# Node phases of a four-layer graph network: block-diagonal maps, normalising on ScalarE, another order of the work within a round, and zero products

**Trace summary.** The page is one execution under the profiler, slowest core; times in us unless marked ns, Lnnn a source line. Parts: engine busy times, 40 slices in busy tenths (PEclk is TensorE's granted clock), DMA queues, the critical chain, the costliest instruction groups (busy, mean ns, idle before and its releaser), DMA issues. The chain is left out here.

```text
span 21888.1 us, 415797 instructions
## 1 busy us (share of the span) xinstructions
PE 17114.5 (78%) x95469; PEld 13028.7 (60%) x95469; DVE 18794.3 (86%) x44437; ACT 8992.1 (41%) x19801; POOL 14537.7 (66%) x15378
## 2 busy tenths in 40 slices
PE   4799977888888888888666655677777777777767
PEld 2555566666666666666455555555555555555555
DVE  8788867999999999999777776688888888888878
ACT  0344412444444444444145553244444444444432
POOL 0577766666666666666477776677777777777754
PEclk9999977999999999999877777888888888888889
DMA  0599943222222222222268885322222222222222
GB/s 31 165 263 265 264 121 77 74 74 74 76 75 76 74 76 74 74 75 74 60 194 243 243 238 147 73 78 79 79 78 79 78 79 78 78 78 78 79 65 54
DMA packets 2001301, 2375.43 MB, mean 109 GB/s; under 512 B 265764, under 2 KB 1534472, under 8 KB 2000808
## 3 DMA queue, kind: packets, MB, share of 16 engines
q1 hardware_dynamic: 1480616, 1333.99, 19.4%
q0 software_dynamic: 520576, 1040.31, 19.1%
HBM read 1578.50 MB, written 794.75 MB: 108 GB/s over the span
## 5 line engine op out<-in xcount | busy, mean ns | idle before, releaser
L1053 POOL DMA_INDIRECT edge_row<-table_src,edge_idx x3136 | 3255.3, 1038 | 1431.4 <-issue 814.1
L623 POOL DMA_INDIRECT edge_row<-table_src,setup_src_cols x3136 | 3412.7, 1088 | 956.5 <-issue 856.9
L1053 POOL DMA_INDIRECT edge_row<-table_dst,edge_idx x3136 | 3199.3, 1020 | 955.3 <-issue 949.6
L670 PE MATMUL edge_ps_a<-edge_msg,edge_same 128*128 128x384 f32 (+1 forms) x6272 | 1980.9, 446 | 1053.8 <-DVE edge_msg L793 779.3
L1063 POOL TENSOR_TENSOR edge_m<-edge_row 128x640 f32<-128x640 f32 x784 | 1438.6, 1835 | 1267.2 <-DVE edge_x L1489 1258.6
L670 PEld LDWEIGHTS edge_ps_a<-edge_msg,edge_same 128*128 128x128 f32 x6272 | 1196.6, 223 | 1696.5 <-issue 986.6
L1213 PE MATMUL edge_ps_v<-edge_w_v,edge_x2t 128*128 128x64 f32 x6272 | 1251.7, 282 | 356.3 <-DVE edge_msg L1537 356.1
L699 ACT COPY edge_out<-edge_ps_a 128x384 f32<-128x384 f32 (+1 forms) x2352 | 1052.4, 462 | 921.6 <-PE edge_ps_a L670 916.8
L1185 PE MATMUL edge_ps_s<-setup_ident,edge_es 36*128 36x36 f32 (+1 forms) x3136 | 373.4, 246 | 1313.9 <-ACT edge_es L1308 1313.9
L1286 ACT COPY edge_x1t<-edge_ring 96x512 f32<-96x512 f32 x784 | 456.4, 582 | 2272.3 <-PE edge_ring L1105 2272.3
L1107 PE MATMUL edge_ring<-setup_ident,edge_x 128*128 128x128 f32 x6272 | 1235.1, 336 | 173.4 <-ACT edge_x1t L1286 172.7
(11 more groups left out here) (386 smaller groups left out, 51143.1 us busy)
## 6 DMA issues: line engine op xcount, KB each, us to landing
edge_dst_b<-in_dst_rows SPq DMA_DIRECT2D x1568, 256.0 KB, 3.6
edge_rows<-edge_out SPq DMA_DIRECT2D x784, 384.0 KB
edge_rows<-edge_out SPq DMA_DIRECT2D x392, 352.0 KB, 4.0
edge_rows<-edge_out SPq DMA_DIRECT2D x392, 336.0 KB, 4.0
edge_rows<-edge_out SPq DMA_DIRECT2D x392, 320.0 KB, 3.8
edge_feat<-in_ea_rows SPq DMA_DIRECT2D x392, 130.0 KB
edge_row<-table_src,setup_src_cols POOLq DMA_INDIRECT x3136, 4.7
edge_row<-table_src,edge_idx POOLq DMA_INDIRECT x3136
```

Of the source, the lines that this page charges most:

```text
L623: pool.indirect_dma_start(row[:, p, g, :], None, e.tsrc[layer], bass.IndirectOffsetOnAxis(ap=e.src[:, t:t + 1], axis=0))\
L670: mm = nc.tensor.matmul(ps_a[:, bank, 0:MW], same[:, b, g], msg[:, b, g], start=True, stop=True)
L1053: pool.indirect_dma_start(row[:, b, k, g, :], None, table, bass.IndirectOffsetOnAxis(ap=idx[:, b, k, g:g + 1], axis=0))\
```

**Old kernel.**

- time, median of 3: 21911.78 us (21902.64 to 21948.04)
- the profiled execution's own time: 21889.78 us
- its span: 21888.1 us
- PE busy in the span: 17114.5 us (78%)
- VectorE (DVE) busy: 18794.3 us (86%)
- ScalarE (ACT) busy: 8992.1 us (41%)
- GpSimd (POOL) busy: 14537.7 us (66%)
- granted TensorE clock, mean: 0.888 of full speed

**Computes.**

```python
h = jnp.maximum(_layernorm(x, axis=-1), 0.0)
x = x + _L0_gnn_ref(h, ...)
h = jnp.maximum(_layernorm(x, axis=-1), 0.0)
x = x + _L1_gnn_ref(h, ...)
h = jnp.maximum(_layernorm(x, axis=-1), 0.0)
x = x + _L2_gnn_ref(h, ...)
h = jnp.maximum(_layernorm(x, axis=-1), 0.0)
x = x + _L3_gnn_ref(h, ...)
```

```python
s, v = _eq_ln(node_input, ln1_w0, ln1_b0, ln1_w1)
src_s = s @ msrc_ws
src_v = jnp.einsum('nud,uk->nkd', v, msrc_wv)
dst_s = s @ mdst_ws + mdst_bs
dst_v = jnp.einsum('nud,uk->nkd', v, mdst_wv)
...
ps, pv = _eq_lin(ns, nv, proj_ws, proj_bs, proj_wv)
x = node_input + _merge(ps, pv)
s2, v2 = _eq_ln(x, ln2_w0, ln2_b0, ln2_w1)
fs, fv = _eq_lin(s2, v2, f1_ws, f1_bs, f1_wv)
fs = fs * a0
fv = fv * a0[:, :, None]
sc = jax.nn.silu(fs[:, :M0])
fv = fv * jax.nn.sigmoid(fs[:, M0:])[:, :, None]
os_, ov = _eq_lin(sc, fv, f2_ws, f2_bs, f2_wv)
return x + _merge(os_ * a0, ov * a0[:, :, None])
```

**Change tried.** Only `node_phase` and its helper that lists weight loads are touched. Weights are packed so that each 128-row block of the turned features is multiplied by its own columns only, without rows of zeros to add to; biases ride on a row of ones of the second block, on the copy out of PSUM, or on a final add, where they had products of their own. ScalarE applies scale and shift of every normalisation (`hidden`, `norm`, `norm2`), the node attribute on evictions, and most copies of PSUM into tables; GpSimd makes the shift after the power. On PE the transposes stand first in a round and the maps after them. The fetches of GpSimd read their indices in place, go into four buffers instead of two, and stand last in its round, which is unrolled. Joining phases end each round of PE with products of zeros by zeros, 128x128 by 128x512, into a bank that nothing reads: four in one round, one in each of the next three. The diff, cut:

```diff
...
-def block_loads(big, cols, ws, wv):
-
-    c = cols
-    return [(big[0:64, 0, c:c + 64], ws), (big[64:96, 0, c + 64:c + 96], wv),
-            (big[96:128, 0, c + 96:c + 128], wv), (big[0:32, 1, c + 128:c + 160], wv)]
+def block_loads(main, second, col, at, ws, wv):
+
+    return [(main[0:64, col:col + 64], ws), (main[64:96, col + 64:col + 96], wv),
...
+    OW = TW if layer in (0, 2) else 2 * W
+    M1, M2 = (416, 128) if layer == 2 else (256, 64)
     parts = [(i, min(HW, DW - HW * i)) for i in range(-(-DW // HW))]
     nfetch = len(parts) + 1
+    RB = 4
...
-            idx = tmp("idx", [P, 2, 2], I32)
-            r_last = tmp("r_last", [P, 2, DW])
-            r_carry = tmp("r_carry", [P, 2, DW])
-            tot = tmp("tot", [P, DW])
-            joined = tmp("joined", [P, W])
-            tot_t = tmp("tot_t", [P, 512])
+            r_last = tmp("r_last", [P, RB, DW])
+            r_carry = tmp("r_carry", [P, RB, DW])
+            tot = tmp("tot", [P, 2, DW])
+            tot_t = tmp("tot_t", [P, 2, 512 if prev == 0 else 2 * P])
...
-        lag_h = lag_x + 1
-        lag_t = lag_h + 1 if inner else lag_h
...
+        lag_n = lag_x + 1
+        lag_h = lag_n + 1
+        lag_t = lag_h + 2 if inner else lag_h
...
-            def fetch(r, b, n):
-                if not early(r):
-                    wait(pool, J, r - 2, "tot")
-                    pool.wait_ge(joined_in[b], 16 * nfetch * n)
+            def fetch(r):
+                p, k = r % RB, r // RB
+                if k:
+                    wait(pool, J, r - RB, "tot")
+                    pool.wait_ge(joined_in[p], 16 * nfetch * k)
                     pool.nop(nofuse=True)
-                nc.gpsimd.tensor_copy(idx[:, b, 0:1], e.last[:, bass.ds(r, 1)]).then_inc(KJ.sem, 1)
-                nc.gpsimd.tensor_copy(idx[:, b, 1:2], e.carry[:, bass.ds(r, 1)]).then_inc(KJ.sem, 1)
-                wait(pool, KJ, r, "idx2")
-                pool.nop(nofuse=True)
...
+            def scales(steps, r, mean, var, out, shift, read):
+
+                if r >= 2:
+                    wait(pool, *read)
+                pool.tensor_tensor(out, var, e.mhalf[:, 0:var.shape[1]], ALU.pow).then_inc(steps.sem, 1)
+                wait(pool, steps, r, "rs")
+                pool.tensor_scalar(shift, mean, out[:, 0:1], -1.0, ALU.mult, ALU.mult).then_inc(steps.sem, 1)
+
+            for i in range(-1, NT + lag_h):
+                r = i - lag_h
+                if inner and 0 <= r < NT:
+                    wait(pool, OB, r, "sq")
+                    scales(KI, r, mvi[:, 0:1], mvi[:, 1:3], rsi[:, r % 2], nbi[:, r % 2], (AN, r - 2, "v"))
+                r = i - lag_x
+                if ffn and 0 <= r < NT:
+                    wait(pool, X, r, "sq")
+                    scales(K2, r, mv2[:, 0:1], mv2[:, 1:3], rs2[:, r % 2], nb2[:, r % 2], (AN2, r - 2, "v"))
+                if opens and 0 <= r < NT:
+                    wait(pool, OA, r, "ve")
+                    scales(KO, r, mv[:, 0:1], mv[:, 1:2], rs[:, r % 2], nb[:, r % 2], (AH, r - 2, "h"))
+                if join and i + 1 < NT:
+                    fetch(i + 1)
...
+                elif ffn:
+                    mm(ps_j[:, 0:W], tot_t[:, b, P:2 * P], wj2[:, :], start=True, stop=False)
+                    t = mm(ps_j[:, 0:P], tot_t[:, b, 0:P], wj1[:, :], start=False, stop=True)
...
+                mm(ps_f[:, 0:384], n2_t[:, P:2 * P], wf1b[:, :], start=True, stop=False)
+                mm(ps_f[:, 0:320], n2_t[:, 0:P], wf1a[:, :], start=False, stop=True).then_inc(PF1.sem, 1)
...
-                for o, c0, cw in ((0, 0, TW), (1, TW, W)):
-                    nc.tensor.matmul(ps_o[:, o, 0:cw], h_t[:, b, 0:P], wo[:, 0, c0:c0 + cw], start=True, stop=False)
-                    mm = nc.tensor.matmul(ps_o[:, o, 0:cw], h_t[:, b, P:2 * P], wo[:, 1, c0:c0 + cw],
-                                          start=False, stop=not inner)
-                    if inner:
-                        mm = nc.tensor.matmul(ps_o[:, o, 0:cw], e.ones[:, :], brow[:, c0:c0 + cw],
-                                              start=False, stop=True)
...
-            rounds(pe, ([(join_maps, lag_x)] if join else []) + ([(tables, lag_t + 1)] if opens else []) +
-                   ([(ffn2, lag_x + 4), (ffn1, lag_x + 2)] if ffn else []) +
-                   ([(turn_tot, lag_s)] if join else []) + ([(turn_h, lag_t)] if opens else []) +
-                   ([(turn_f1, lag_x + 3), (turn_n2, lag_x + 1)] if ffn else []), NT)
...
+                mm(ps_o[:, b, 0, 0:M1], h_t[:, b, 0:P], wo1[:, :], start=True, stop=True)
+                second = ps_o[:, b, 1, 0:M2] if layer == 2 else ps_o[:, b, 0, M1:M1 + M2]
+                mm(second, h_t[:, b, P:2 * P], wo2[:, :], start=True, stop=True).then_inc(PO.sem, 1)
...
+            def warm(r, p, k):
+
+                for _ in range(4 if p == 0 else 1):
+                    mm(ps_k[:, :], zeros[:, 0:P], zeros[:, :], start=True, stop=True)
+
+            rounds(pe, ([(turn_tot, lag_s)] if join else []) + ([(turn_h, lag_t)] if opens else []) +
+                   ([(turn_f1, lag_x + 4), (turn_n2, lag_x + 2)] if ffn else []) +
+                   ([(join_maps, lag_x)] if join else []) + ([(tables, lag_t + 1)] if opens else []) +
+                   ([(ffn2, lag_x + 5), (ffn1, lag_x + 3)] if ffn else []) + ([(warm, 0)] if join else []), NT, RB)
...
+                af(n2[:, b, 0:C0], xp[:, b, 0:C0], ACT.Identity, scale=rs2[:, b, 0:1], bias=nb2[:, b])\
+                    .then_inc(AN2.sem, 1)
+                af(n2[:, b, C0:W], xp[:, b, C0:W], ACT.Identity, scale=rs2[:, b, 1:2]).then_inc(AN2.sem, 1)
...
+                af(th[:, b], ps_f[:, 0:192], ACT.Tanh, scale=attr_half[:, bass.ds(r, 1)]).then_inc(AF1.sem, 1)
+                af(f1[:, b], ps_f[:, 0:384], ACT.Identity, scale=attr(r)).then_inc(AF1.sem, 1)
...
+                af(h[:, p], xs(r), ACT.Relu, scale=rs[:, b], bias=nb[:, b]).then_inc(AH.sem, 1)
...
+                af(hn[:, b, 0:C0], h[:, p, 0:C0], ACT.Identity, scale=rsi[:, b, 0:1], bias=nbi[:, b])\
+                    .then_inc(AN.sem, 1)
+                af(hn[:, b, C0:W], h[:, p, C0:W], ACT.Identity, scale=rsi[:, b, 1:2]).then_inc(AN.sem, 1)
...
+                    af(h_t[:, b, 0:P], ps_h[:, 0:P], ACT.Identity, scale=gcol[:, 0, 0:1], bias=gcol[:, 0, 1:2])\
+                        .then_inc(AO.sem, 1)
+                    af(h_t[0:32, b, P:2 * P], ps_h[0:32, P:2 * P], ACT.Identity, scale=gcol[0:32, 1, 0:1])\
+                        .then_inc(AO.sem, 1)
...
+            rounds(act, ([(turned_tot, lag_s)] if join else []) +
+                   ([(turned_h, lag_t), (store_tables, lag_t + 2)] if opens else []) +
+                   ([(turned_f1, lag_x + 4), (turned_n2, lag_x + 2)] if ffn else []) +
+                   ([(factors, lag_f)] if join and H else []) + ([(norm, lag_h + 1)] if inner else []) +
+                   ([(hidden, lag_n)] if opens else []) +
+                   ([(gates, lag_x + 3), (norm2, lag_x + 1)] if ffn else []), NT, RB)
...
-                    done(tt(joined[:, :], ps_j[:, 0:W], attr(r, W), ALU.mult))
-                    wait(dve, X, r, "y")
-                    done(tt(xs(r), xs(r), joined[:, :], ALU.add))
+                    dve.nop(nofuse=True)
+                    done(stt(out=xs(r), in0=ps_j[:, 0:W], scalar=attr(r), in1=xs(r), op0=ALU.mult, op1=ALU.add))
...
-                done(ts(n2[:, 0:C0], xp[:, b, 0:C0], mv2[:, 0:1], rs2[:, 0:1], ALU.subtract, ALU.mult))
-                done(ts(n2[:, C0:W], xp[:, b, C0:W], rs2[:, 1:2], None, ALU.mult))
...
-                done(tt(f1[:, b], ps_f[:, 0:384], attr(r, 384), ALU.mult))
...
-                done(ts(th[:, b], th[:, b], 0.5, 0.5, ALU.mult, ALU.add))
-                wait(dve, F[2], r, "th")
-                done(tt(f1[:, b, 0:128], f1[:, b, 0:128], th[:, b, 0:128], ALU.mult))
...
+                done(stt(out=f1[:, b, 0:128], in0=th[:, b, 0:128], scalar=1.0, in1=f1[:, b, 0:128],
+                         op0=ALU.add, op1=ALU.mult))
                 fv = f1[:, b, 192:384].rearrange("p (c k) -> p c k", c=3)
-                done(tt(fv, fv, th[:, b, 128:192].unsqueeze(1).to_broadcast([P, 3, 64]), ALU.mult))
...
+                done(stt(out=fv, in0=th[:, b, 128:192].unsqueeze(1).to_broadcast([P, 3, 64]), scalar=1.0, in1=fv,
+                         op0=ALU.add, op1=ALU.mult))
...
-                done(tt(oo[:, b], ps_g[:, 0:W], attr(r, W), ALU.mult))
-                wait(dve, F[3], r, "o1")
-                done(tt(oo[:, b], oo[:, b], xs(r), ALU.add))
...
+                done(stt(out=oo[:, b], in0=ps_g[:, 0:W], scalar=attr(r), in1=xs(r), op0=ALU.mult, op1=ALU.add))
...
-                done(ts(h[:, b], xs(r), mv[:, 0:1], rs[:, 0:1], ALU.subtract, ALU.mult))
-                wait(dve, OB, r, "c")
-                done(ts(h[:, b], h[:, b], 0.0, None, ALU.max))
...
-                    done(nc.vector.tensor_copy(tab[:, b, 0:2 * W].rearrange("p (a w) -> p a w", a=2),
```

(218 more changed lines are left out.)

465 lines of the change are left out of this document (194 added, 271 removed).

**Effect.** Run time went up by 0.9%.

The changed kernel takes 22118.4 us (median of 4, 22091.88 to 22137.75) where the kernel before takes 21914.8 us: 204 us slower, a ratio of 1.009 with a 95% interval of 1.0075 to 1.0105. The profiled execution took 22137.75 us, its span is 22135.8 us. On the page VectorE's busy time falls from 18794.3 to 18165.6 us and ScalarE's rises from 8992.1 to 9614.1 us.

A forecast was written before the change was run, and what follows sets the result against it. VectorE was taken to carry most of the last node phase and GpSimd to pace the second; the five phases, 2683 us, were to sum to 2595, 88 less, about 21825 us, 8 in 10 within 21680 and 22000.

The forecast's parts named there:

- 1.7 us a round off VectorE: Last node phase: VectorE loses the scaled 128x384 eviction, both normalising passes, one gate pass and one output pass, by estimate 1.7 us.
- The wait for the join: Last node phase: VectorE's join waits for PE's map, which now follows the transposes in the round that made the totals.
- nine operations: Last node phase, PE ahead of the join: seven transposes of some 0.25 us and two products, 2.2 us, 0.3 covered.
- the round loses 1.7 and gains 2.0 us: Last node phase: VectorE's savings against the new wait and partly exposed zero products, taking 633 us to 665 us.
- the 665 us foreseen: Forecast length of the last node phase, 633 us before the change.
- The products of zeros: Joining phases, PE: bursts of four zero products partly exposed, costing 0.1 us a round in the last phase.
- The second and the fourth phase: Second falls from 660 to 630 us as index copies and their wait go; fourth, alike with fewer fetches, 550 to 510.
- two short shifts: Second phase, GpSimd: the shifts that come, with exposed zero products, as copies and wait go; no size of their own.
- GpSimd's pace: Second phase: GpSimd, 448 us busy of 660, sets the pace; first fetches wait 63.1 us in 500 for index copies.
- The first and the third phase: First, without a join, falls from 320 to 250 us; third loses 1.0 and gains 1.2 us a round, 520 to 540.
- half of its 223: First node phase: VectorE loses half of its 223 us, so the phase takes 250 us.
- The way in which it was to end slower: Joining phases: PE's clock stays at 0.69, 1.0 us a round more in four phases, 392 us, making 22215 us; slower 0.26.

**Why the prediction was wrong.**

The forecast was 88 us less; measured were 204 us more. The main cause is the order of the work in the last node phase. It went from 633 to 911 us, because VectorE, PE and ScalarE there work one after the other. VectorE's gate, the product of f1 (the first feed-forward map, scaled by ScalarE) with the sigmoid, waits 2.5 us a round for ScalarE's f1; this waits for PE's maps, which stand behind PE's transposes; these wait for VectorE's totals, which stand behind the gate. With PE's maps first in that phase alone it took 632 us and the kernel 21828.3; with the gate one round later alone 704 and 21883.9 (the kernel before, timed beside both, 21916.5); with both 539 and 21715.4 (the kernel before beside it 21893.9).

- **What bounds the last phase.** The forecast took 1.7 us a round off VectorE, and most of that came off: its busy time fell by 137 us, 1.4 us a round. Since the engine then waited 4.6 us a round, nothing of it was gained. With PE's maps first alone the phase was still no faster than before (632 us to 633), VectorE waiting 1.5 us a round for f1; only when this wait was gone, too, did the phase fall below its old time, by 94 us. How much of these the work taken off VectorE gives, and how much the lighter maps on PE, was not separated.
- **The wait for the join.** With the transposes first, VectorE's join was to wait 1.9 us a round for PE (2.2 us of nine operations at full clock, 0.3 covered); measured were 176.7/84 = 2.1 us. The wait is there, but its size came out in part by luck. At full clock the nine operations took 1.5 us (21611.76 to 21613.23 us of the changed kernel's trace), since the transposes start 0.11 us apart there and not the 0.25 us taken for each; at a granted clock of 0.50 they took 2.7 us (21413.79 to 21416.51), and the phase ran at 0.82 in the mean.
- **The step that failed: "the round loses 1.7 and gains 2.0 us".** It followed the lists of VectorE and PE against each other and took ScalarE as free since it was busy for a quarter of the phase. The gate's wait for f1 was not in the sum; 210.0 us in 84 rounds, 2.5 us a round or 245 us in the phase. By size that is what lies between the 665 us foreseen and the 911 measured; with the gate one round later, which takes away this wait and leaves the one for the join, the phase took 704 us.
- **The products of zeros.** Foreseen as a small loss, partly exposed. In the last phase PE waited for VectorE's totals in every one of 84 rounds, so that none was exposed ahead of the join. Without them the kernel was about 140 us slower (22260.4 us): PE's granted clock fell from 0.79 and 0.87 to 0.50, the lower of its two levels (1.2 GHz), in the second and fourth phases, and from 0.82 to 0.66 in the last. In the changed kernel they pay, above all in the last phase, which lost 119 us without them; whether they do with its order mended was not run.
- **The second and the fourth phase.** Foreseen at 630 and 510 us, measured 665 and 555. In the second, index copies and the wait for them go from GpSimd's round (14.4 + 13.6 + 2.5 + 63.1 us in 78 rounds, 1.2 us). What comes costs as much: the shifts 0.8 us (23.1 + 18.1 us, and 14.3 us idle ahead of them, in 69 rounds), and 0.4 us of issue time ahead of the fetches of the sum (48.6/69 - 24.1/78), which the wait for the index may have covered. The term was written as "two short shifts" and not worked out. GpSimd's pace, as the forecast had it, still holds the phase, but not alone: 25.9 us in these 69 rounds it waits for VectorE's variance, behind the join. With the maps first in all joining phases that wait is gone and the second phase took 620 us. In the fourth GpSimd's idle time and shifts show the same exchange, and 50.5 us in 95 rounds of waiting for the variance (13440 to 13940 us); with the maps first it rose to 612 us, and what then sets it was not isolated.
- **The first and the third phase** came out as foreseen (250 and 250, 540 and 530 us), the first although VectorE lost 88 us there and not half of its 223.
- **The way in which it was to end slower,** PE's clock staying at 0.69 in the joining phases, is not what happened: it was granted 0.79 to 0.97 there. It was the only way to a slower kernel that the forecast named.

The Trainium skill, "PSUM — Partial Sum Buffer", section "Engine vs sequencer instructions", states that the queues of ScalarE, VectorE and GpSimd are strictly first in, first out, and that matrix products start and complete in program order. The trace agrees: PE waited 2.8 us a round ahead of the transpose of the totals (235.2/84), with feed-forward maps behind it that needed nothing of them.

Left open: 20 us of the span's growth lie outside the node phases. The first edge loop alone took 43 us more, 2117 instead of 2074, from the first to the last instruction of one VectorE line; in the five other kernels that were run, with the same first phase and the same loop, it took 2083 to 2101 us. Why was not looked into.

**What to carry to other kernels.**

When the order of stages on one engine changes, go once round all engines: take the first stage of each list, ask in which round and behind which stages its input is made, and see whether the path comes back to the start within one round; the round then is the sum of the engines and not the largest of them, however idle each looks (here 2.46 + 3.38 + 1.57 of the 7.68 us of a round). A better order is no property of one list: maps first took 279 us off the last phase and put 163 us on the third. A stage at the head of a list that needs the tail of another engine's list can be put one round later if its buffers allow it; here that took 207 us off.

**What the hardware showed that was not expected.**

PE's granted clock counts where other engines wait for PE. With products of zeros the second phase ran at 0.79 with PE busy for 497 of 665 us; without them at 0.50 with 431 of 681 us. There, where GpSimd sets the pace, it cost 16 us; in the last phase, where PE's work is a part of the ring, a fall from 0.82 to 0.66 cost 119. A transpose of 128 columns of that phase, without the products of zeros (21300 to 22200 us), and with both the maps first and the gate one round later, at a clock of 0.96 (21250 to 21650 us):

```profile
L1977 PE MATMUL node_ps_t<-setup_ident,node_f 128*128 128x128 f32 x88 | 37.0, 421 | 0.0
L1977 PE MATMUL node_ps_t<-setup_ident,node_f 128*128 128x128 f32 x81 | 22.1, 273 | 0.0
```

The Trainium skill, "TensorE: Matmul & The Clock Gate", section on the HAM clock gate, says that the throttled state is the default and activity releases it; these runs agree. The first phase stays unexplained: without zeros in either kernel, PE was busy for 176 us before and after, with 1035 records in 320 us at 0.97 and with 658 in 250 us at 0.75, and the runs don't show why the denser stretch got the lower clock.

A ScalarE pass with a scale and a bias of their own for each partition is dearer than a copy of the same size: 128x128 out of PSUM took 458 ns where the plain copy, another operation, took 266 (21300 to 22050 us of the changed kernel):

```profile
L2053 ACT ACTIVATE node_n_t<-node_ps_t,node_gcol 128x128 f32<-128x128 f32 x84 | 38.4, 458 | 94.2 <-PE node_ps_f L1970 94.2
...
L2036 ACT COPY node_tot_t<-node_ps_t 128x128 f32<-128x128 f32 x84 | 22.4, 266 | 221.6 <-PE node_ps_t L1936 221.6
```

The Trainium skill, "ScalarE: Activation LUTs", section "What ACT_TABLE_LOAD costs", states that each such operand of one value for each partition adds about 93 ns; for two that is 186 ns by estimate. The trace's 458 - 266 = 192 ns agrees.
